# Reordered normalise, maxima and value copy in an attention loop, with an earlier parameter copy and a moved weight split

## What was changed

1. Prologue, VectorE: the copy of the transposed parameters `par` comes after the first half's normalise, ahead of the second half's statistics.
2. VectorE, slot 0 of groups with a scan block to read: the score maxima of blocks 0 and 1 come ahead of the read product; before, they came behind the first of the state sums.
3. VectorE, slot 3: the normalise of the context of batch b+2 comes ahead of softplus; before, it came behind the drive product.
4. ScalarE, slot 3: the copy of the first value tile comes after 8 of the 16 decay exponentials; before, after all 16.
5. VectorE, expert jobs: the low part of block 2 is made at the head of a job's program; before, at the end of the program of the job ahead. `AHEAD` is 3 and stays so.

```diff
--- before.py
+++ after.py
@@ -759,8 +759,8 @@
                 token_stats(x_sb, half, half + 1)
                 if half == 0:
                     token_normalise(x_sb, 0, 1)
-            dve.wait_ge(parT_done, 1)
-            dve.tensor_copy(par[:, :], R0[:, 0:NPAR]).then_inc(par_ready, 1)
+                    dve.wait_ge(parT_done, 1)
+                    dve.tensor_copy(par[:, :], R0[:, 0:NPAR]).then_inc(par_ready, 1)
             token_normalise(x_sb, 1, 2)
             dve.wait_ge(last_loaded, 16)
             dve.bn_stats(last_stats[:, :], last_n[:, :]).then_inc(ls_done, 1)
@@ -933,6 +933,8 @@
                     shared_hidden(c)
                 if ahead:
                     context_stats(b + 2, g * 2 + (r // 2 + 1), p)
+                if before and r == 0 and attend:
+                    maxima(b, p, (0, 1))
                 if before:
                     h, m = before
                     n = h * DB + m + 1
@@ -952,7 +954,7 @@
                             context_moments(b + 2, p)
                         if i == 1 and ahead:
                             context_var(b + 2, p)
-                        if i == 0 and attend:
+                        if i == 0 and attend and r != 0:
                             maxima(b, p, (0, 1))
                     dve.wait_ge(sum_ready, n * SUM_STEPS)
                     dve.scalar_tensor_tensor(yT[:, m, :], qT[:, m, bass.ds(h * P, P)], col["D_skip"][:, m:m + 1], y_sum,
@@ -964,6 +966,8 @@
                 if attend and not before:
                     maxima(b, p, (0, 1))
                 if r == 3 and one:
+                    if ahead:
+                        context_normalise(b + 2, p)
                     softplus(g - 1)
                 if attend:
                     maxima(b, p, (2, 3))
@@ -981,7 +985,7 @@
                     second_norm(g - 2)
                 if now and r == 3:
                     drive_block(*now)
-                if ahead:
+                if ahead and not (r == 3 and one):
                     context_normalise(b + 2, p)
                 if r == 2 and one:
                     pre_softplus(g - 1)
@@ -1119,7 +1123,7 @@
             shared_add(5)
             for n in range(2 * NB, 3 * NB):
                 shared_hidden(n)
-                if 0 <= n - 2 * NB - 2 < AHEAD:
+                if 0 <= n - 2 * NB - 2 < 2:
                     weights_low(0, n - 2 * NB - 2)
 
             for t in range(JT):
@@ -1141,6 +1145,8 @@
                                   ALU.mult).then_inc(y_scaled, 1)
 
             def job(j):
+                for c in range(2, AHEAD):
+                    weights_low(j, c)
                 for c in range(NI):
                     n = j * NI + c
                     dve.wait_ge(silu_done, n + 1)
@@ -1165,8 +1171,6 @@
                 dve.wait_ge(d_done, (j + 1) * NI)
                 for t, (_, rows) in enumerate(JTILES):
                     dve.tensor_copy(y_out[0:rows, t, :], DBK[t][0:rows, :]).then_inc(D_evac, 1)
-                for c in range(2, AHEAD):
-                    weights_low(j + 1, c)
 
             dve.engine_nop().then_inc(y_scaled, JT)
             job(0)
@@ -1313,10 +1317,14 @@
                     exponentials(b, p, (2, 3))
                 elif is_int(b, B):
                     prob_out(B - 1, (B - 1) % 2)
+                if now and r == 3:
+                    decay_exp(*now, range(0, 8))
+                    if attend:
+                        value_out(b, p, 0)
                 if now:
-                    decay_exp(*now, range(0 if r == 3 else 8, NS))
+                    decay_exp(*now, range(8, NS))
                 if attend:
-                    for n in range(NT):
+                    for n in range(1 if now and r == 3 else 0, NT):
                         value_out(b, p, n)
                 if r == 2 and one:
                     first_softplus(g - 1)
```

## The program it belongs to

```python
x = x + xattn(_layernorm(x), ctx_768, ...)    # 32 batches, 16 heads of 32, context 257 x 384, own layer norms, softmax
x = x + ssm(_layernorm(x), ...)               # delta = softplus(u @ Wd + bd); h = exp(delta*A)*h + (delta*u)*B; y = h.C + u*D
x = x + ffn(_layernorm(x), ...)               # top 2 of 8 experts, silu(x @ Wg) * (x @ Wu) @ Wd, plus the shared expert
```

## The kernel as it stood

| | |
|---|---|
| time, median of 3 runs | 1357.07 us (1356.81 to 1360.11) |
| profiled execution | 1358.97 us, span 1357.2 us |
| TensorE (PE) busy | 1244.1 us, 92% |
| VectorE (DVE) busy | 921.7 us, 68% |
| ScalarE (ACT) busy | 721.5 us, 53% |
| GpSimd (POOL) busy | 190.4 us, 14% |
| chain that ended last | PE 81%, DVE 11%, issue 3%, ACT 3% |
| a group in the hardware loop, 365.36 to 447.10 us | PE 76.10, DVE 73.78, ACT 57.80 us busy of 81.74 |

### One profiled run, no edit

One profiled execution on the slowest core, in us unless ns is written; L12 is line 12 of the kernel. 1 busy time (PEld: TensorE's weight loads), 2 busy tenths in 40 slices (PEclk: granted clock), 3 DMA queues, 4 the chain that ended last, 5 costly groups with the idle time before them and its releaser, 6 DMA issues.

```text
span 1357.2 us, 20512 instructions
## 1 busy us (share of the span) xinstructions
PE 1244.1 (92%) x6638; PEld 974.9 (72%) x6639; DVE 921.7 (68%) x1418; ACT 721.5 (53%) x1736; POOL 190.4 (14%) x249
## 2 busy tenths in 40 slices
PE   4899999989899898989957999999999999999993
PEld 2477776867677676767834455688999898898893
DVE  5133349999898998989898984335556546466664
ACT  2355557667676767767663721234445434455552
POOL 5000000000000000000000006773101010110111
PEclk9999999999999999999977999999999999999997
DMA  6011021200202011020123006656757655577673
GB/s 230 18 40 28 17 90 28 89 19 24 90 16 89 25 47 57 15 89 17 63 75 116 1 0 218 138 116 105 203 154 203 197 149 165 139 198 230 183 206 66
DMA packets 157868, 134.10 MB, mean 99 GB/s; under 512 B 30210, under 2 KB 131892, under 8 KB 155636
## 3 DMA queue, kind: packets, MB, share of 16 engines
q1 hardware_dynamic: 150148, 120.00, 30.2%
q0 software_dynamic: 7664, 13.38, 4.6%
HBM read 118.37 MB, written 12.87 MB: 97 GB/s over the span
## 4 chain that ended last, share of the span: by engine, by line
PE 81%; DVE 11%; issue 3%; ACT 3%; POOL 0%; DMA 0%; DVEq 0%; ACTq 0%; POOLq 0%
PE K L1466 13%; PE K L1474 12%; PE T L1647 11%; PE K L1647 10%; PE S L1655 8%; PE S L1484 4%; PE Y L1511 3%; PE S L1537 3%; PE R L1580 2%; PE Y L1655 2%; PE K L1420 2%; DVE work L852 2%; PE T L1452 2%; PE T L1528 2%; PE Y L1512 2%
## 5 line engine op out<-in xcount | busy, mean ns | idle before, releaser
L1095 DVE TENSOR_TENSOR w_part<-ffn,w_part 128x1536 fp32r<-128x1536 f32 x91 | 159.8, 1756 | 90.7 <-ACT w_part L1370 90.2
L1466 PE MATMUL K<-work 128*128 128x257 f32 x768 | 181.8, 394 | 0.0
L1474 PE MATMUL K<-work 128*128 128x512 f32 x384 | 170.0, 592 | 0.0
L1258 ACT ACTIVATE work<-work 128x124 f32<-128x124 f32 x512 | 157.6, 390 | 17.8 <-DVE work L858 12.3
L1466 PEld LDWEIGHTS K<-work 128*128 128x128 f32 x768 | 147.8, 198 | 24.8 <-ACT work L1221 3.4
L1647 PE MATMUL T<-xgT,w_part 128*128 128x256 f32 (+1 forms) x1056 | 157.2, 298 | 5.5 <-DVE xgT L1101 3.3
L1647 PEld LDWEIGHTS T<-xgT,w_part 128*128 128x128 f32 x1056 | 148.4, 190 | 18.6 <-issue 8.3
L1647 PE MATMUL K<-xgT,w_part 128*128 128x256 f32 (+1 forms) x1056 | 156.1, 297 | 0.0
L1370 ACT CAST w_part<-ffn 128x1536 fp32r<-128x1536 f32 x91 | 134.0, 1475 | 28.4 <-PE Y L1655 26.7
L1647 PEld LDWEIGHTS K<-xgT,w_part 128*128 128x128 f32 x1056 | 146.9, 191 | 0.0
L858 DVE TENSOR_TENSOR_SCAN work<-work 128x2048 f32<-128x2048 f32 x32 | 141.4, 4418 | 0.9 <-ACT work L1258 0.3
(11 more groups left out here) (208 smaller groups left out, 1864.0 us busy)
## 6 DMA issues: line engine op xcount, KB each, us to landing
ffn<-in_L_ffn_Wg SPq DMA_DIRECT2D x91, 256.0 KB, 3.0
ffn<-in_L_ffn_Wu SPq DMA_DIRECT2D x91, 256.0 KB, 3.3
ffn<-in_L_ffn_Wd SPq DMA_DIRECT2D x91, 256.0 KB, 3.8
work<-bc_scratch SPq DMA_DIRECT2D x16, 1024.0 KB, 4.7
work<-in_ctx SPq DMA_DIRECT2D x32, 384.0 KB, 3.3
ffn<-slot_rows SPq DMA_DIRECT2D x9, 768.0 KB, 4.5
x_sb<-in_x SPq DMA_DIRECT2D x2, 1024.0 KB, 6.8
work<-qT SPq DMA_DIRECT2D x128, 16.0 KB, 1.9
```

Of the source, the lines that this page charges most:

```text
L1095: dve.tensor_tensor(w_part[:, c % WS, 1, :, :], w_raw[:, c % WS, :, :], w_part[:, c % WS, 0, :, :], ALU.subtract).then_inc(w_low, 1)
L1258: act.activation(later(decay[:, n, :]), later(dt[:, m, :]), ACT.Exp, scale=A_sb[:, m, n:n + 1]).then_inc(decay_ready, 1)
L1466: ins = mm(KV[m % 2][:, 0:N], k_w_sb[:, c, m * P:(m + 1) * P], ctxT[:, p, c, 0:N], start=(c == 0), stop=(c == CB - 1))
L1474: ins = mm(KV[n % 2][:, :], ctxT[:, p, c, n * P:(n + 1) * P], v_w_sb[:, c, :], start=(c == 0), stop=(c == CB - 1))
```

## A guess before measuring

TensorE and VectorE were taken to bound the changed attention loop together. Loop 18.5, prologue 2.9 and end 0.3 us sum to 21.7 us, from 1357.1 to about 1335.5 us, range 1328 to 1346 us.

## Timing with the edit

The kernel now needs 1.6% less time.

| | before | after |
|---|---|---|
| median | 1358.05 us (1356.81 to 1360.11, 4 runs) | 1336.46 us (1336.19 to 1337.88, 4 runs) |
| ratio | 1 | 0.9842, 95% interval 0.9825 to 0.9859 |
| span of the profiled execution | 1357.2 us | 1336.1 us |
| a group in the hardware loop | 81.74 us | 79.10 us |

The kernel is 21.5 us faster (1358.05 x 0.0158; 19.1 to 23.8 us by the interval). The predicted 1335.5 us is 1 us off. The parts behind it are not the predicted ones, as the next sections show. The kernel before scatters more than the kernel after: in two later series its median was 1357.71 us (19 runs) and 1356.68 us (22 runs), against which the gain would be 21.3 and 20.2 us.

What follows compares the result with a forecast made beforehand.

Steps and rivals of the forecast that it cites:

- The wait for the normalise goes, almost free: Attention loop: with the normalise ahead of softplus, where VectorE idles 1.56 us, TensorE's waits, the last five about 4.3 us each, go.
- The gain of a group, 3.4 us: Attention loop: VectorE shortened by 0.86 us and 3.0 us of score waits, together some 3.9; 3.4 us taken for five groups.
- The early maxima as a cost of half a microsecond: Slot 0, VectorE: the two maxima ahead of the read product may wait about half a microsecond for their scores.
- a stall of VectorE by 4.3 us in each group: Unfavourable case, attention loop: maxima ahead of the read product stall VectorE by what TensorE gains; slower overall given chance 0.02.
- ScalarE's value copy frees the key banks in time: Attention loop, slot 3: ScalarE's earlier value copy keeps the key banks free in time; no separate gain given.
- The parameters' copy, 2.9 us: Prologue: ScalarE's sixteen feature copies start about 2.9 us earlier, and that chain leads straight to the attention: 2.9 us.
- The low part of block 2, 0.3 us: Expert loop: nothing counted; at the end a useless subtraction disappears, but a 1.44 us queue step stays: perhaps 0.3 us.
- Exposed jump, 7 us in the unfavourable case: Expert loop, unfavourable case: the jump delays each of seven jobs by 1 us, total about 1361 us; slower given chance 0.02.

## Looking back

### Why the prediction was right in total, and where its steps missed

**Main cause.** The kernel got 21.5 us faster, and 14 us of it come from the attention loop, where a group of four batches fell from 81.74 to 79.10 us. What sets the group is one chain of latencies through its boundary, from VectorE's second sum in slot 3 to TensorE's scores of blocks 2 and 3 in slot 0. Before, two paths of the same length led there, 16.86 us: TensorE's over the late context normalise, transpose, keys and first scores, and VectorE's over normalise, scan, read product and a state sum to the maxima that the next exponentials need. The early normalise shortens the first, the early maxima the second. Now the chain goes over scan, decay exponentials and score exponentials, and takes 14.22 us. The rest of a group is the same 64.88 us in both (81.74 - 16.86 and 79.10 - 14.22). With the normalise alone moved the stretch took 16.26 us (437.87 to 454.13) and the group 81.15, which leaves 64.89; with normalise and maxima moved, 14.23 and 79.11, which leaves 64.88. These are groups in which TensorE kept its full clock behind the stretch.

**The wait for the normalise goes, almost free: right.** TensorE waited 4.3 us a group for it before and not at all after. The normalise fell into a gap of VectorE, where it left a wait of 0.78 us from 1.56. The half clock that TensorE was granted behind each of these waits went with them: the mean granted clock is 0.98 from 60 to 690 us before and 1.00 from 60 to 674 us after. The prediction did not reckon with it. It had not lengthened the groups, since VectorE's maxima came no sooner: at the first boundary half clock delayed the first scores by 1.3 us (7.20 against 5.88 us behind the scan's start), and the next scores came after 10.06 us either way.

**The gain of a group, 3.4 us: mis-sized, it was 2.64.** The prediction reckoned it as VectorE's 0.86 us plus its 3.0 us of waits for scores, less 0.5 us, in the belief that VectorE was then full. It wasn't: VectorE still waits 1.4 us a group for scores, and its busy time stayed at 73.5 of now 79.1 us. The limit was the latency of the chain, not the load of an engine. Five groups at 3.4 us and a first one at 1.5 us made the predicted 18.5 us; the traces show 14.1 us between the two kernels, 13.8 us with only the loop changed.

**The early maxima as a cost of half a microsecond: wrong, and the step that matters most.** They were counted as a price, but without them there is hardly a gain: VectorE's own path to the late maxima was as long as TensorE's (the exponential ended at 375.23 us, TensorE's work at 375.30). With the normalise alone moved, the kernel took 1356.99 against 1357.71 us, ratio 1.0003 (0.9972 to 1.0034): TensorE's 4.3 us came back as waits for the value copy (2.2 us) and for exponentials (1.2 to 3.2 us) whose maxima stood behind the read product and a state sum. With normalise and maxima both, it took 1344.11 us, ratio 0.9897 (0.9859 to 0.9935). Without the early normalise, the early maxima (with the value copy) cost 4.8 us, ratio 1.0035 (1.0009 to 1.0061), since VectorE stood still 2.9 to 4.4 us for scores. The prediction named this danger, a stall of VectorE by 4.3 us in each group; it is real without the early normalise, and the normalise in the same change takes it away.

**ScalarE's value copy frees the key banks in time: not quite, and what it pays comes by the clock.** TensorE still waits 1.21 us for the second value copy. With the copy left in its old place that wait was 2.2 to 2.6 us, and a steady group took 79.11 us all the same. But behind two of these waits TensorE got half its clock, the first group of the hardware loop was 1.7 us longer, and the last scan of the attention part came 2.45 us later than with the copy moved (652.68 against 650.23 us), although the attention began 0.8 us earlier (60.19 against 61.02 us). By the times, 1344.11 against 1342.41 us, this is 1.7 us, and the two series of four runs overlap.

**The parameters' copy, 2.9 us: right as far as the traces show.** The feature copies started at 12.5 instead of 15.7 us, and the first context transpose came 2.8 us earlier. No run had this edit alone. In the seven traces without it that transpose came at 59.47 to 61.02 us, in the one with it at 57.98, so the gain is somewhere between 1.5 and 3.0 us.

**The low part of block 2, 0.3 us: wrong.** Alone it made the kernel 2.0 us faster, ratio 0.9985 (0.9975 to 0.9995), which is 0.7 to 3.4 us. Two things were overlooked. At the end the prediction took a 1.44 us step of VectorE's queue as a cost that would stay; it was the queue waiting for the useless subtraction, and went with it: 1.6 us from the last copies to the row cast became 0.1. At the entry of the expert loop the later subtraction holds back a weight load, and with it the 768 KB row load and the eight 256 KB output stores that stand behind it in the same queue. In the profiled execution of before these filled the DMA engines (share 1.11) when TensorE entered the loop, and it stood still 2.17 us and then ran at half its clock; after, the share was 0.06 and there was no gap. With the low part left where it was and only the stores held back, the gap was gone too, but the time fell by only 0.5 us, ratio 0.9992 (0.9979 to 1.0005). In five profiled executions with the stores in flight the gap was 0.42 to 2.17 us, so that part of the gain varies, and the 3.8 us that the two traces show are its upper end. In the medians nearly all of the 2.0 us can be the tail's 1.6.

**Exposed jump, 7 us in the unfavourable case: didn't happen.** In the loop the low part still follows the output copies at once (931.51 us behind a copy that began at 930.91), and the jobs took the same time.

**Why the total fitted all the same.** The loop gave 4.4 us less than forecast (14.1 for 18.5), the low part gave some 5 us more in the two traces (1.6 and 3.8 for 0.3), and 1.0 us was lost between the attention part and the routing, where TensorE had half its clock for longer. These nearly cancel, and that is luck: most of the low part's surplus, the 3.8 us at the loop's entry, is a high value of a cost that varies. A fit of 1 us in the total does not confirm the terms.

### What to carry to other kernels

When a wait is taken away, follow the chain to the next instruction that would be waited for, on every engine, and reorder there as well: here the early normalise alone was worth nothing clear of the noise, the early maxima alone (with the value copy) cost 4.8 us, and normalise and maxima together gave 14 us. When two engines are near full, measure the one stretch of latency that closes the loop before reckoning by busy time. And look at what a later or earlier semaphore lets out into a shared DMA queue, above all ahead of a jump into a loop.

### What the runs showed of the hardware

TensorE's entry into a loop can be delayed by DMA traffic of others, though the profile shows nothing that it waits for. With the DMA engines' share at 1.04 to 1.14 in the 5 us ahead, the entry cost 0.42, 0.58, 0.93, 2.02 and 2.17 us in five profiled executions; with 0.02, 0.06 and 0.67 it cost nothing in three. In that stretch the profile counts one or two packets of an instruction queue among the DMA queues (one in the kernel before between 875 and 884 us, two in the kernel after between 859 and 868), and TensorE's program has a branch on the job's width at that place. This fits the Trainium skill, page Runtime: NRT & Kernel Launch, section Instruction fetch mechanics, which says that a sequencer fetches its instructions over a DMA queue of its own and that a taken branch to a page that is not at hand has to wait for that fetch. That the fetch itself was late is inferred; the runs show only the traffic, the gap and its end when the traffic was moved.

Behind the 2.17 us gap TensorE was granted half its clock, 1.2 of 2.4 GHz, for a time. Windows of the kernel before (length, busy us of PE, PEld, DVE, ACT, POOL, granted clock, DMA share, GB/s):

```profile
882.00:883.50 1.50, 0.00 (x0) 0.00 (x0) 0.08 (x1) 0.00 (x0) 1.04 (x2) 1.00 1.05 292
883.50:885.00 1.50, 1.47 (x9) 1.48 (x10) 0.00 (x0) 0.00 (x0) 1.20 (x2) 0.89 1.39 163
885.00:887.00 2.00, 2.00 (x9) 2.00 (x8) 0.00 (x0) 0.00 (x0) 1.65 (x2) 0.50 1.00 221
887.00:889.00 2.00, 2.00 (x12) 2.00 (x12) 0.00 (x0) 0.12 (x1) 1.43 (x2) 0.73 0.98 119
```

The clock was full in the gap and fell only behind it, and the products of the first weight block then took 1.5 us more in all (5.15 against 3.62 us). Behind the gaps of 0.42 to 0.93 us it did not fall.

In the attention loop the clock fell behind every wait of TensorE of 4.15 to 4.31 us (five in each of four traces) and behind none of 1.15 to 1.25 us. In between the length of the wait does not decide it: with the normalise alone moved, a wait of 2.23 us was followed by half clock in one group (362.13 us) and by the full clock in the next (443.28 us). A fall costs time only where TensorE is the last to arrive. Where VectorE's maxima were late anyway the stretch took 16.25 us with half clock and 16.26 us without; with normalise and maxima moved it took 15.10 us with half clock and 14.23 us without.
